# New order tables for the five engines of an attention-and-convolution kernel on eight cores

## The chip, the cores and the metric

One Trainium2 chip, eight cores, all running the same program on their own four images of a batch of 32. Each core has TensorE (PE in the rows), VectorE (DVE), ScalarE (ACT), GpSimd (POOL), SyncE (SP, which here only issues DMAs), an SBUF of 128 partitions that the engines share, and a PSUM that TensorE writes and VectorE and ScalarE also use. The metric is the device time of the slowest core in microseconds (us).

## What is computed

An image is 56 x 56 pixels of 96 channels, float32. The program applies an outlook attention and a depthwise convolution, each behind a group norm over 32 groups of three channels, and each added onto what it was given. Cut to what matters:

```
v      = gn(x) @ W_v                                   # 96 x 96
a      = mean over 2x2 of gn(x) @ W_a                  # 28x28 windows, 12 heads, 9 x 9 logits
a      = softmax(a * scale, over the 9 source taps)
out    = einsum('bnpqk,bnpkd->bnpqd', a, v_patches)    # 9 outputs from 9 neighbours, per window and head
y      = fold(out) @ W_o + b_o                         # overlapping 3x3 patches added
x      = x + y
x      = x + depthwise_conv3x3(gn(x), sign(w))         # per channel
```

## The kernel before, in words

**Images and halves.** Each core has images 0 to 3. Image 0 (`SHARED`) does not get products of its own: its twelve heads ride, four each, as extra partitions on images 1 to 3. Its second stage, the convolution, comes last, under the number 4 (`TAIL`). Each image's attention is worked in two halves (0 upper, 1 lower), so a step is named kind:image.half.piece: `mul:2.1.3` is the step `mul` of image 2, lower half, piece 3.

**Front of a half.** `in` transposes the image (TensorE), `ga0`, `sq0`, `gb0`, `norm0` make the first group norm, `pa` and `pb` pool 2 x 2 pixels, `log` are nine logit matmuls (L1184), `logr` takes a logit piece out of PSUM (L626, L628). Then the softmax, over an array `att` of 108 partitions: `max` (L1086), `sub` (minus the maximum, L596), `exp` (ScalarE, L976), `sum` (L1092), `inv` (reciprocal, L1098), `up` (ScalarE, L981), `mul` (times the inverse, L604), `high` (a cast to float16, L635 on ScalarE, L637 on VectorE) and `low` (what the cast lost, again float16, L613). `sub`, `mul` and `low` come in thirds of a half (pieces 0, 3, 6; 108x1260 elements, or 108x1008) or in ninths; both GpSimd and VectorE can run them, and `pa`, `pb`, too. `high` is VectorE's or ScalarE's.

**Moving the weights.** SyncE copies the finished float16 parts to the `stack` from which TensorE reads them: 12 DMAs a part by the step `stack` (L742, L747). Image 0's parts go to HBM first (`stash`, L756) and come back with the later images (`xstack`, L772, L778). `low` may not overwrite a part that is still being moved: it waits for the DMA of the half before.

**Products.** Images 1 to 3 have 64 products each, and these are the kernel's long middle. A product is: TensorE spreads a weight over its channels into PSUM (`bcast`, L1208, two buffers `bc0`, `bc1`); VectorE multiplies it with the values (`product`, L1111, four buffers `prod`); TensorE adds two halves of it to `acc` through W_o (`add`, L1226). GpSimd may add the two halves ahead (`pre`, L885); TensorE's `add` then needs one matmul fewer. ScalarE takes `acc` out (`yout`, L989, L997).

**Convolution.** Its group norm is `ga1`, `sq1` (ScalarE, L969), `gb1`, `gb1r` (L954), `norm1` (GpSimd, L854 to L856) and `centre` (L876 to L878). `rim` (L715, L718) writes the normalized image into the padded buffer XP, of which there is one: it waits until the image before has been convolved. An image is seven strips of eight rows. VectorE's strips are eight `tap` steps in PSUM (L1121) behind ScalarE's `ctr` (L1012); GpSimd's are eight `ptap` steps (L892), each behind ScalarE's `signed` (L1027); TensorE's are `conv` and `join`, of images 3 and 4 only. `out` and `store` take the strips away.

**What sets the order.** Nothing is scheduled by a program at run time: five tables at L85 to L230 (SYNC, TENSOR, SCALAR, VECTOR, GPSIMD) list the steps that each engine runs, in that order and written out by hand. An engine takes its next step, waits on semaphores until what the step needs is done, and runs it; whatever stands behind it waits too. A step may be named in one engine's table or in another's, where both have code for it.

## Time and profile before

| | us |
|---|---|
| median of three runs | 501.83 (501.5 to 504.63) |
| the profiled execution | 501.41 |
| its span on the slowest core (core 2) | 499.6 |
| TensorE busy | 461.7 (92%) |
| VectorE busy | 442.5 (89%) |
| GpSimd busy | 378.6 (76%) |
| ScalarE busy | 288.1 (58%) |

The span is what lies between the core's first and last instruction; 1.8 us of the execution's time lie around it. Spans of the eight cores run from 494.6 to 499.6 us. Times below are counted from the span's start. The products of image 1 begin at 101 us and those of image 3 end at 438, so the kernel has a start of 101 us, a middle of 337 and a tail of 61.

### The profile page before, as it was taken

Reading aid. Unit: us, or ns where it says so; the run is one execution under the profiler, and the core shown is the slowest. Engines: PE = TensorE matmul, PEld = TensorE weight load, DVE = VectorE, ACT = ScalarE, POOL = GpSimd, SP = SyncE. Lnnn points to the kernel's source line nnn. Section 1 sums busy time; section 2 is a strip of 40 time slices with the busy share of each in tenths; the row PEclk is TensorE's granted clock in tenths of the full one; section 3 lists DMA queues with packets and bytes.
Section 4 is the critical chain, followed back from the end, with each engine's and each line's share of the span. In section 5 each row is a group of like instructions: output and inputs, shape, how many; then the busy total and the mean of one; then the engine's idle time right before and its main releaser. Section 6 shows DMA issues by size and latency. Waiting matters only on the chain.

```text
span 499.6 us, 6214 instructions; the slowest of 8 cores (494.6 to 499.6 us)
## 1 busy us (share of the span) xinstructions
PE 461.7 (92%) x1906; PEld 258.1 (52%) x1906; DVE 442.5 (89%) x490; ACT 288.1 (58%) x462; POOL 378.6 (76%) x324
## 2 busy tenths in 40 slices
PE   5899897997998999999999989999999999999983
PEld 3765654553543455444554545555546554454542
DVE  4489996899896899999888999999999999985993
ACT  4789985991543775655655353416216533159884
POOL 5357995697779598589779989868757956727895
PEclk9899997999998999999999999999999999999997
DMA  7614374400378704205340065006810000000122
GB/s 159 190 31 113 98 196 109 114 28 0 65 86 115 114 6 101 52 0 50 60 97 1 1 101 135 28 0 99 159 25 14 14 16 28 16 0 14 56 69 83
DMA packets 23736, 33.00 MB, mean 66 GB/s; under 512 B 3368, under 2 KB 22112, under 8 KB 23672
## 3 DMA queue, kind: packets, MB, share of 16 engines
q1 hardware_dynamic: 23704, 32.62, 31.6%
q8 instruction: 15, 0.25, 0.2%
q14 instruction: 17, 0.14, 0.1%
HBM read 11.82 MB, written 9.49 MB: 43 GB/s over the span
## 4 chain that ended last, share of the span: by engine, by line
PE 52%; POOL 16%; DVE 11%; issue 9%; ACT 5%; DMA 4%; SPq 1%; POOLq 0%; ACTq 0%; DVEq 0%
PE acc L1226 24%; PE bc L1208 11%; POOL home L892 7%; PE side L1184 4%; DVE prod L1111 4%; PE side L1192 3%; POOL part L613 3%; PE acc L1224 3%; DMA part_stash<-part 3%; POOL att L604 2%; PE bc L1184 2%; PE acc L1274 2%; DVE top L1092 2%; PE side L1157 2%; POOL prod L885 2%
## 5 line engine op out<-in xcount | busy, mean ns | idle before, releaser
L1226 PE MATMUL acc<-prod,wo 128*128 128x392 f32 x524 | 196.2, 497 | 2.3 <-POOL prod L885 2.3
L1111 DVE TENSOR_TENSOR prod<-bc,VAL 128x784 f32<-128x784 f32 x192 | 180.2, 962 | 15.0 <-PE bc L1208 11.0
L885 POOL TENSOR_TENSOR prod<-prod 128x392 f32<-128x392 f32 x122 | 126.8, 1050 | 55.9 <-DVE prod L1111 55.7
L1226 PEld LDWEIGHTS acc<-prod,wo 128*128 128x128 f32 x524 | 96.3, 190 | 61.8 <-POOL prod L885 10.7
L1208 PE MATMUL bc<-stack,sel 128*128 128x392 f16 x432 | 100.6, 337 | 10.1 <-DVE prod L1111 9.0
L1208 PEld LDWEIGHTS bc<-stack,sel 128*128 128x128 f16 x432 | 39.7, 98 | 77.3 <-DVE prod L1111 30.0
L1121 DVE SCALAR_TENSOR_TENSOR strip<-XP,taps,strip 96x448 f32<-96x448 f32 x98 | 66.5, 678 | 7.2 <-ACT strip L1012 6.1
L613 POOL TENSOR_TENSOR part<-att,part 108x1260 f16<-108x1260 f32 (+3 forms) x24 | 62.9, 2633 | 6.7 <-ACT part L635 3.1
L626 ACT ACTIVATE att<-side,ba 108x392 f32<-108x392 f32 (+1 forms) x48 | 45.1, 981 | 28.6 <-PE side L1184 27.5
L892 POOL TENSOR_TENSOR home<-home,signed 96x448 f32<-96x448 f32 x48 | 54.9, 1146 | 7.5 <-ACT signed L1027 3.9
L604 POOL TENSOR_TENSOR att<-att,top 108x504 f32<-108x504 f32 (+3 forms) x28 | 47.3, 1705 | 8.2 <-ACT top L981 7.9
L596 POOL TENSOR_TENSOR att<-att,top 108x1260 f32<-108x1260 f32 (+3 forms) x29 | 52.1, 1813 | 1.1 <-DVE top L1086 1.1
L1184 PE MATMUL side<-pooled,wa 96*108 96x392 f32 (+1 forms) x108 | 46.6, 531 | 4.0 <-ACT att L626 3.2
L635 ACT ACTIVATE part<-att 108x1260 f16<-108x1260 f32 (+1 forms) x15 | 35.6, 2381 | 9.2 <-POOL att L604 8.6
L976 ACT ACTIVATE att<-att 108x1260 f32<-108x1260 f32 (+1 forms) x24 | 29.0, 1216 | 13.4 <-POOL att L596 12.0
L1086 DVE TENSOR_REDUCE top<-att 108x140 f32<-108x1260 f32 (+1 forms) x24 | 33.1, 1410 | 1.1 <-ACT att L626 1.1
L1092 DVE TENSOR_REDUCE top<-att 108x140 f32<-108x1260 f32 (+1 forms) x24 | 33.5, 1404 | 0.6 <-ACT att L976 0.6
L1274 PEld LDWEIGHTS acc<-idn 96*96 96x96 f32 x268 | 30.6, 172 | 5.5 <-issue 5.5
L1274 PE MATMUL acc<-idn 96*96 96x112 f32 x268 | 32.7, 270 | 0.0
L1192 PE MATMUL side<-XN,wv 96*96 96x392 f32 (+1 forms) x64 | 28.1, 542 | 2.1 <-DVE VAL L637 1.2
L1184 PEld LDWEIGHTS side<-pooled,wa 96*108 96x108 f32 x108 | 18.0, 181 | 19.5 <-ACT att L626 9.0
L1027 ACT ACTIVATE signed<-XP,taps 96x448 f32<-96x448 f32 x32 | 21.0, 662 | 12.1 <-POOL home L892 11.9
(119 smaller groups left out, 581.6 us busy)
## 6 DMA issues: line engine op xcount, KB each, us to landing
tok_in<-in_x SPq DMA_DIRECT2D x35, 168.0 KB, 3.7
stack<-part SPq DMA_DIRECT2D x18, 275.3 KB
out<-tok_out SPq DMA_DIRECT2D x28, 168.0 KB, 2.1
stack<-part SPq DMA_DIRECT2D x18, 256.9 KB
part_stash<-part SPq DMA_DIRECT2D x6, 275.3 KB
stack<-part_stash SPq DMA_DIRECT2D x6, 275.3 KB
part_stash<-part SPq DMA_DIRECT2D x6, 256.9 KB
stack<-part_stash SPq DMA_DIRECT2D x6, 256.9 KB
```

The costliest lines, as they stand in the source:

```text
L596: ins.tensor_tensor(att[b][:, c, :], att[b][:, c, :], over_taps(top[b][:, c]), ALU.subtract).then_inc(done(engine, step), 1)
L604: ins.tensor_tensor(att[b][:, c, :], att[b][:, c, :], over_taps(top[b][:, c]), ALU.mult).then_inc(done(engine, step), 1)
L613: ins.tensor_tensor(low, a4(i, h)[:, :, r], high, ALU.subtract).then_inc(done(engine, step), 1)
L626: ins = nc.scalar.activation(to, source, ACT.Identity, scale=1.0 if scale is None else scale, bias=bias)
L885: nc.gpsimd.tensor_tensor(p[:, 0, :], p[:, 0, :], p[:, 1, :], ALU.add).then_inc(done("gpsimd", ("pre",)), 1)
L892: nc.gpsimd.tensor_tensor(y, y, signed[:, pool_taps.index((i, part, n)) % 2, :, :], ALU.add).then_inc(done("gpsimd", ("ptap",)), 1)
L1111: nc.vector.tensor_tensor(prod[:, slot_no(i, g) % PRODUCTS, :, :].rearrange("c a (i j) -> c a i j", j=WIN), b, v, ALU.mult).then_inc(done( ...
L1121: nc.vector.scalar_tensor_tensor(home(i)[:, rows_of_strip(part), :] if last else y, around(i, part, t), sg[:, t:t + 1], y, ALU.mult, ALU.a ...
L1184: nc.tensor.matmul(bank[0:QN, 0:ROWS[h] * WIN], wa[:, k, :, :], pooled[:, 0:ROWS[h], :], start=True, stop=True).then_inc(done("tensor", (" ...
L1208: last = nc.tensor.matmul(banks(i, g)[0:LANES, a, 0:UNIT], sel[:, which, :], stack[h][:, qi, ki * TAPS + kj, si:si + HALF, sj:sj + WIN], s ...
L1226: last = nc.tensor.matmul(acc[0:LANES, 0:UNIT], wo[:, :], prod[:, slot_no(i, g) % PRODUCTS, a, :], start=False, stop=s == LAST[c] and a == ...
L1274: nc.tensor.matmul(bank[0:CH, 0:moving.shape[-1]], idn[0:CH, 0:CH], moving, start=True, stop=True).then_inc(done("tensor", ("warm",)), 1)
```

## The change

No function changes. The five tables are replaced by others, three lines shorter, so that every line of code behind them stands three lower in the changed kernel (L1111 becomes L1108). Of image 1's upper half `sub`, `mul` and `low` now come in thirds, where they came in ninths; image 0's upper half stays in ninths.

Steps that go from one engine to another, by the number in each table: VectorE 480 steps to 481 (`logr` 12 to 20, `mul` 8 to 11, `low` 12 to 10, `sub` 7 to 6, `high` 9 to 7, `rim` 5 to 4, `join` 3 to 2, `Vr` 10 to 9, `pb` 4 to 3, `pa` 1 to 0); GpSimd 276 to 269 (`pre` 122 to 131, `mul` 28 to 19, `sub` 29 to 24, `low` 24 to 20, `pa` 7 to 8, `pb` 4 to 5); ScalarE 370 to 367 (`logr` 60 to 52, `high` 15 to 17, `rim` 3 to 4, `join` 1 to 2, `Vr` 22 to 23). TensorE runs 174 warming steps in place of 151. All else is order. Two lines of SYNC, and the end of GPSIMD, as they read before and after:

```diff
 SYNC = """
-load:0.1 load:0.6 load:0.5 load:0.0 load:0.3 load:0.2 load:0.4 setup:0.1 load:1.1 load:1.6 load:1.5 setup:0.0
+load:0.1 load:0.6 load:0.0 load:0.5 load:0.4 load:0.3 load:0.2 setup:0.0 load:1.1 load:1.6 load:1.5 setup:0.1
...
 GPSIMD = """
...
-pre:3.34 ptap:2.2.5 pre:3.35-37 ptap:2.2.6 pre:3.38 ptap:2.2.7 pre:3.40-43 pre:3.45-58 pre:3.60-63 norm1:3 centre:3
-ptap:3.2.0-6 norm1:4 ptap:3.2.7 centre:4 ptap:3.5.0-7 ptap:4.2.0-7 ptap:4.5.0-7
+ptap:2.2.4-5 pre:3.45 ptap:2.2.6 pre:3.46-47 ptap:2.2.7 pre:3.48-58 pre:3.60-62 norm1:3 centre:3 norm1:4 ptap:3.2.0-7
+ptap:3.5.0-2 centre:4 ptap:3.5.3-7 ptap:4.2.0-7 ptap:4.5.0-7
```

(`setup:0.0` brings the group matrix `grp` and weights, `setup:0.1` what is needed later.) ScalarE's table has, between the last `yout` of image 3 and the first `signed` of its GpSimd strip, these steps that it did not have there before: `ctr:2.5`, `ctr:3.4`, two `outr` more, `ga1r:4`, `sq1:4.0-1` and `gb1r:4`; and its `ctr:2.6` now stands behind `gb1r:3`, where it stood ahead of `sq1:3`.

**First place: around the 32nd product of image 1.** In the rows, `att0`, `top0` and `part1` belong to the softmax of image 2's upper half, and `bc`, `VAL`, `prod` to image 1's products. A row of VectorE that reads `L613` or `L610` is `low`, `L604` or `L601` is `mul`, `L1086` and `L1083` `max`, `L1092` and `L1089` `sum`. VectorE before:

```order
L1111 TENSOR_TENSOR prod<-bc1,VAL0 128x784
L1086 TENSOR_REDUCE top0<-att0 108x140
L1092 TENSOR_REDUCE top0<-att0 108x140
L1098 RECIPROCAL top0<-top0 108x140
L1092 TENSOR_REDUCE top0<-att0 108x140
L604 TENSOR_TENSOR att0<-att0,top0 108x1260
L1111 TENSOR_TENSOR prod<-bc0,VAL1 128x784
L1111 TENSOR_TENSOR prod<-bc1,VAL1 128x784
L1092 TENSOR_REDUCE top0<-att0 108x140
L1111 TENSOR_TENSOR prod<-bc0,VAL1 128x784
L1111 TENSOR_TENSOR prod<-bc1,VAL1 128x784
L1111 TENSOR_TENSOR prod<-bc0,VAL1 128x784
```

VectorE of the change:

```order
L1089 TENSOR_REDUCE top0<-att0 108x140
L1095 RECIPROCAL top0<-top0 108x140
L1108 TENSOR_TENSOR prod<-bc0,VAL1 128x784
L1108 TENSOR_TENSOR prod<-bc1,VAL1 128x784
L1108 TENSOR_TENSOR prod<-bc0,VAL1 128x784
L1108 TENSOR_TENSOR prod<-bc1,VAL1 128x784
L610 TENSOR_TENSOR part1<-att0,part0 108x9x5x28
L1108 TENSOR_TENSOR prod<-bc0,VAL1 128x784
L1108 TENSOR_TENSOR prod<-bc1,VAL1 128x784
L601 TENSOR_TENSOR att0<-att0,top0 108x1260
L1108 TENSOR_TENSOR prod<-bc0,VAL1 128x784
L1108 TENSOR_TENSOR prod<-bc1,VAL1 128x784
```

The `mul` ahead of two products with `VAL1` is gone, and six products further a `low` and a `mul` stand between products, two products apart. GpSimd there, with its `pre` (L885, L882), `mul`, `low` and the four small steps of a `norm0`, before:

```order
L885 TENSOR_TENSOR prod<-prod 128x392 x2
L613 TENSOR_TENSOR part1<-att0,part0 108x9x5x28
L885 TENSOR_TENSOR prod<-prod 128x392
L854 TENSOR_TENSOR stats<-numbers,stats 96x1
L855 TENSOR_TENSOR stats<-stats,numbers 96x1
L856 TENSOR_TENSOR stats<-stats 96x1
L864 TENSOR_TENSOR stats<-stats,numbers 96x1
L604 TENSOR_TENSOR att0<-att0,top0 108x1260
L885 TENSOR_TENSOR prod<-prod 128x392 x4
```

GpSimd of the change:

```order
L882 TENSOR_TENSOR prod<-prod 128x392 x3
L851 TENSOR_TENSOR stats<-numbers,stats 96x1
L852 TENSOR_TENSOR stats<-stats,numbers 96x1
L853 TENSOR_TENSOR stats<-stats 96x1
L861 TENSOR_TENSOR stats<-stats,numbers 96x1
L882 TENSOR_TENSOR prod<-prod 128x392 x4
L610 TENSOR_TENSOR part1<-att0,part0 108x9x5x28
L882 TENSOR_TENSOR prod<-prod 128x392 x2
L601 TENSOR_TENSOR att0<-att0,top0 108x1260
```

The `low` and the `mul` of GpSimd now stand behind three and four `pre` steps, each of which waits for a product of VectorE.

**Second place: behind the last product.** VectorE's `product` of image 3 ends, and its taps of image 2 (`home1`) and the `rim` of image 3 (L718, L715, from `home2`) follow. Before:

```order
L1111 TENSOR_TENSOR prod<-bc0,VAL1 128x784
L1121 SCALAR_TENSOR_TENSOR strip<-XP,taps,strip 96x448
L1111 TENSOR_TENSOR prod<-bc1,VAL1 128x784
L1121 SCALAR_TENSOR_TENSOR strip<-XP,taps,strip 96x448 x4
L1121 SCALAR_TENSOR_TENSOR home1<-XP,taps,strip 96x448
L1121 SCALAR_TENSOR_TENSOR strip<-XP,taps,strip 96x448 x7
L1121 SCALAR_TENSOR_TENSOR home1<-XP,taps,strip 96x448
L718 TENSOR_SCALAR XP<-home2,stats 96x28x56 x2
L1121 SCALAR_TENSOR_TENSOR strip<-XP,taps,strip 96x448 x7
```

VectorE of the change:

```order
L1108 TENSOR_TENSOR prod<-bc0,VAL1 128x784
L1118 SCALAR_TENSOR_TENSOR strip<-XP,taps,strip 96x448
L1108 TENSOR_TENSOR prod<-bc1,VAL1 128x784
L1118 SCALAR_TENSOR_TENSOR strip<-XP,taps,strip 96x448 x4
L1118 SCALAR_TENSOR_TENSOR home1<-XP,taps,strip 96x448
L1118 SCALAR_TENSOR_TENSOR strip<-XP,taps,strip 96x448 x7
L1118 SCALAR_TENSOR_TENSOR home1<-XP,taps,strip 96x448
L1118 SCALAR_TENSOR_TENSOR strip<-XP,taps,strip 96x448 x7
L1118 SCALAR_TENSOR_TENSOR home1<-XP,taps,strip 96x448
L715 TENSOR_SCALAR XP<-home2,stats 96x28x56 x2
L1118 SCALAR_TENSOR_TENSOR acc<-XP,taps,acc 96x448 x2
```

Between the last product and the `rim` there are now three strips' ends (rows with `home1`) and 21 taps, where there were two and 13. GpSimd's tail, from the `centre` of image 3 (L876 to L878, L873 to L875) on, before:

```order
L876 TENSOR_TENSOR centre<-taps,stats 96x1
L877 TENSOR_TENSOR centre<-centre,numbers 96x1
L878 TENSOR_TENSOR centre<-taps,stats 96x1
L892 TENSOR_TENSOR home2<-home2,signed 96x448 x7
L854 TENSOR_TENSOR stats<-numbers,stats 96x1
L855 TENSOR_TENSOR stats<-stats,numbers 96x1
L856 TENSOR_TENSOR stats<-stats 96x1
L892 TENSOR_TENSOR home2<-home2,signed 96x448
L876 TENSOR_TENSOR centre<-taps,stats 96x1
L877 TENSOR_TENSOR centre<-centre,numbers 96x1
L878 TENSOR_TENSOR centre<-taps,stats 96x1
L892 TENSOR_TENSOR home2<-home2,signed 96x448 x8
```

GpSimd of the change:

```order
L873 TENSOR_TENSOR centre<-taps,stats 96x1
L874 TENSOR_TENSOR centre<-centre,numbers 96x1
L875 TENSOR_TENSOR centre<-taps,stats 96x1
L851 TENSOR_TENSOR stats<-numbers,stats 96x1
L852 TENSOR_TENSOR stats<-stats,numbers 96x1
L853 TENSOR_TENSOR stats<-stats 96x1
L889 TENSOR_TENSOR home2<-home2,signed 96x448 x11
L873 TENSOR_TENSOR centre<-taps,stats 96x1
L874 TENSOR_TENSOR centre<-centre,numbers 96x1
L875 TENSOR_TENSOR centre<-taps,stats 96x1
L889 TENSOR_TENSOR home2<-home2,signed 96x448 x5
```

The `norm1` of image 4 (`stats`), which stood behind seven `ptap` steps, now stands ahead of the first.

## Rows read from the trace of the kernel before

**Rows 1.** The page's first part: busy time of each engine, share of the span.
```profile
PE 461.7 (92%) x1906; PEld 258.1 (52%) x1906; DVE 442.5 (89%) x490; ACT 288.1 (58%) x462; POOL 378.6 (76%) x324
```
**Rows 2.** Stretches: length, busy time (instructions) by engine, clock, DMA share, GB/s.
```profile
0.00:101.00 101.00, 86.61 (x490) 58.61 (x490) 79.44 (x79) 79.49 (x138) 68.34 (x75) 0.95 0.49 125
101.00:173.10 72.10, 65.71 (x231) 34.49 (x229) 62.46 (x56) 37.84 (x55) 59.42 (x31) 0.98 0.48 69
...
sum 499.60, PE 461.68 PEld 258.14 DVE 442.48 ACT 288.10 POOL 378.55; mean PE 57.71 PEld 32.27 DVE 55.31 ACT 36.01 POOL 47.32
```
**Rows 3.** One stretch alone, from product 1.32 to the last product; same columns.
```profile
173.10:438.10 265.00, 257.73 (x983) 138.54 (x983) 256.19 (x290) 124.43 (x183) 208.82 (x174) 1.00 0.25 48
```
**Rows 4.** VectorE's instructions from 173.1 to 438.0, by shape.
```profile
L604 DVE TENSOR_TENSOR att<-att,top 108x1260 f32<-108x1260 f32 x3 | 9.5, 3180 | 0.0
L596 DVE TENSOR_TENSOR att<-att,top 108x1008 f32<-108x1008 f32 x1 | 4.1, 4066 | 0.0
L628 DVE TENSOR_SCALAR att<-side,ba 108x392 f32<-108x392 f32 x4 | 3.7, 925 | 0.8 <-PE side L1184 0.6 <-POOL part L613 0.2
L1121 DVE SCALAR_TENSOR_TENSOR strip<-XP,taps,strip 96x448 f32<-96x448 f32 x73 | 49.4, 677 | 1.3 <-ACT strip L1012 0.9
L1098 DVE RECIPROCAL top<-top 108x140 f32<-108x140 f32 x9 | 9.0, 1005 | 0.0
L718 DVE TENSOR_SCALAR XP<-home,stats 96x1568 f32<-96x1568 f32 x2 | 2.8, 1398 | 0.9 <-issue 0.9
L637 DVE COPY VAL<-side 96x392 f32<-96x392 f32 x2 | 1.1, 550 | 0.0
L637 DVE CAST part<-att 108x1260 f16<-108x1260 f32 x2 | 3.1, 1541 | 0.0
L613 DVE TENSOR_TENSOR part<-att,part 108x1260 f16<-108x1260 f32 x1 | 3.0, 3047 | 0.0
```
**Rows 5.** Timeline, VectorE and GpSimd: start, length, instruction (idle before).
```profile
140.14 0.97 DVE L1111 TENSOR_TENSOR prod<-bc,VAL 128x784 f32<-128x784 f32 x1 [0.78 <-PE bc L1208]
141.03 3.05 DVE L637 CAST part<-att 108x1260 f16<-108x1260 f32 x1
144.89 1.41 DVE L637 CAST part<-att 108x1260 f16<-108x1260 f32 x1
149.19 2.42 DVE L613 TENSOR_TENSOR part<-att,part 108x1260 f16<-108x1260 f32 x1 [0.24 <-DMA part_stash<-part]
170.30 1.45 DVE L604 TENSOR_TENSOR att<-att,top 108x1260 f32<-108x1260 f32 x1
...
140.49 2.36 POOL L604 TENSOR_TENSOR att<-att,top 108x1260 f32<-108x1260 f32 x1
142.82 1.98 POOL L885 TENSOR_TENSOR prod<-prod 128x392 f32<-128x392 f32 x1
```
**Rows 6.** Timeline at the end of the start: ScalarE, TensorE, VectorE.
```profile
77.76 2.47 ACT L635 ACTIVATE part<-att 108x1260 f16<-108x1260 f32 x1 [2.31 <-POOL att L604]
81.12 2.95 PE L1184 MATMUL side<-pooled,wa 96*108 96x392 f32 x4 [2.80 <-ACT att L626]
...
80.25 4.56 DVE L613 TENSOR_TENSOR part<-att,part 108x504 f16<-108x504 f32 x4 [1.74 <-ACT part L635]
88.05 0.56 DVE L588 TENSOR_TENSOR pooled<-pc 96x392 f32<-96x392 f32 x1 [3.23 <-PE side L1184]
99.64 1.47 DVE L1092 TENSOR_REDUCE top<-att 108x140 f32<-108x1260 f32 x1 [0.40 <-ACT att L976]
101.02 1.85 DVE L1111 TENSOR_TENSOR prod<-bc,VAL 128x784 f32<-128x784 f32 x2
```
**Rows 7.** Chain that ended last, in order of time: start, length, what.
```profile
1.65 0.43 SPq L732
9.45 4.47 DMA grp<-group
136.58 12.51 DMA part_stash<-part
169.54 1.32 PE acc L1226 x4
```
**Rows 8.** Timeline behind the last product, by engine: VectorE, ScalarE, GpSimd, TensorE.
```profile
437.13 0.97 DVE L1111 TENSOR_TENSOR prod<-bc,VAL 128x784 f32<-128x784 f32 x1
442.43 5.01 DVE L1121 SCALAR_TENSOR_TENSOR strip<-XP,taps,strip 96x448 f32<-96x448 f32 x7 [0.85 <-ACT strip L1012]
448.41 2.10 DVE L718 TENSOR_SCALAR XP<-home,stats 96x1568 f32<-96x1568 f32 x2 [0.26 <-POOL stats L856]
...
456.35 1.59 ACT L969 ACTIVATE squared<-home,stats 96x1568 uint8<-96x1568 f32 x1
...
451.99 6.24 POOL L892 TENSOR_TENSOR home<-home,signed 96x448 f32<-96x448 f32 x5 [1.43 <-ACT signed L1027]
464.70 30.72 POOL L892 TENSOR_TENSOR home<-home,signed 96x448 f32<-96x448 f32 x24
...
495.56 0.87 PE L1165 MATMUL side<-idn,home 96*112 96x96 f32 x4 [2.95 <-POOL home L892]
```

More of the change, by code:

```diff
@@ new lines @@
+sum:1.1.1 product:1.8 inv:1.1.1 product:1.9 mul:0.1.3 product:1.10-11 sum:1.1.2 product:1.12-13 inv:0.1.2
+product:1.14-15 sum:1.1.0 product:1.16 inv:1.1.0 product:1.17 inv:1.1.2 low:0.1.6 product:1.18 logr:2.0.8
+product:1.19-22 high:1.1.1 product:1.23-24 logr:2.0.1 product:1.25-26 low:1.1.6 logr:2.0.5 product:1.27-28 pb:2.1
+max:2.0.0 product:1.29-30 max:2.0.1-2 product:1.31 sum:2.0.0 inv:2.0.0 sum:2.0.1 inv:2.0.1 product:1.32-35 low:2.0.0
+product:1.36-37 mul:2.0.3 product:1.38-39 logr:2.1.7 product:1.40-42 sum:2.0.2 product:1.43 inv:2.0.2 pb:3.0
```

258 lines of the change are left out of this document (125 added, 133 removed).

## The prediction

> **What bounds the kernel now.** I read the page's busy shares first: TensorE is busy for 92% of the span and VectorE for 89% [rows 1], both too near the end for either to be the bound of the whole. So I cut the span at products. In the start, up to 101 us, no engine is above 87 of 101 us [rows 2]: this is a chain, not an engine. From the 33rd product of image 1 (product 1.32, at 173.1) to the end of the last, which I call P (438.1), TensorE is busy for 257.7 of 265.0 us and VectorE for 256.2 [rows 3]. They take turns as the bound, and VectorE idles there for 265.0 - 256.2 = 8.8 us. Behind P comes a tail of 61.5 us, in which one thing runs nearly without a break to the end: GpSimd's `ptap` steps, 24 of them in 30.72 us, to 495.42, and TensorE's last transposes start at 495.56 [rows 8].
>
> The view that matters most is VectorE by shape [rows 4], held against single rows of the timeline [rows 5]. A cast of 1260 elements took 1.41 us at 144.89, and 3.05 at 141.03, where GpSimd had begun a `mul` of 2.36 at 140.49 that ended at 142.85; the cast ended 1.23 later, nearly a free cast's length. A `mul` of VectorE took 1.45 at 170.30 with nothing on GpSimd, and 3.18 in the mean of three in the middle. GpSimd's `pre` behind its `mul` was slow as well, 1.98. So the two engines hold each other up, whoever comes second. I call this a collision and price it by the excess over a free row: three `mul` 3 x (3.18 - 1.45) = 5.2, two casts 2 x (1.54 - 1.41) = 0.3, a `low` 3.05 - 2.42 = 0.6, a `sub` of 1008 elements 4.07 - 0.8 x 1.45 = 2.9 (an estimate: 1008 is 0.8 of 1260, and `sub` is priced as `mul`), two `rim` copies 2 x (1.40 - 1.05) = 0.7 by the tail's pair of 2.10 [rows 8]. That is 9.7 us in nine steps, 1.08 each, the only large sum that the change can take from the middle.
>
> The Trainium skill ("SBUF — State Buffer", section "Who interferes with whom") calls this an exclusive lock on a port pair: whoever issues first holds it for the whole instruction; VectorE's casts in their two-port modes and its instructions with two SBUF inputs want it, its reductions do not. The trace agrees in the cast above, 3.05 against 1.41. By that rule a `low` or `mul` of 1260 elements on VectorE, two inputs from SBUF, still locks GpSimd out and is locked out by it; it speaks against moving more of them to VectorE, which is rival C below.
>
> **The start, to the first product.** Five things change.
> (1) `setup:0.0`, with `grp`, goes ahead of three loads of image 1, each 0.43 to issue. The chain spends 4.47 us on that DMA [rows 7]; I take back 1.2.
> (2) VectorE idles for 3.23 us at 84.8, waiting for logits of half 0.1. What is late there is ScalarE: its cast waits 2.31 for a GpSimd `mul`, the `logr` steps stand behind the cast, and TensorE waits 2.80 for them [rows 6]. In the change those `mul` are VectorE's thirds, and `pb:0.1` comes earlier, so I let this gap go, -3.2, and keep VectorE's short ones.
> (3) `sum:0.1.2` (1.47) moves behind a product and `pb:1.1` (0.56) goes to GpSimd [rows 6]: -2.0.
> (4) VectorE's work from its first logits to the last `low` of half 1.0 grows by about 3.4. The `low` of image 1 come out nearly even (three thirds by 2.42 [rows 5] against six ninths by 4.56/4 = 1.14 [rows 6], with two ninths of image 0 less); two `mul` thirds take the place of a ninth and image 0 adds one; two `sub` thirds take the place of three ninths; two `logr` come (0.93 each), two `Vr` and a `pb` go (0.55 each) [rows 4]. These are estimates by free rows.
> (5) Beside the last thirds GpSimd has nothing left to run, which I enter as one collision less, -1.1; and the `sub` of half 0.1 is a shorter third, -0.4.
> Sum: -1.2 - 3.2 - 2.0 + 3.4 - 1.1 - 0.4 = -4.5. Bounds: 0, if the gap only moves, and -7, if most of (4) hides in it as well.
>
> **Products 1.0 to 1.31: nothing.** What ends last there is a chain of image 0's parts: a DMA of 12.51 us to HBM, on which `low:1.1` waits before it may overwrite a part [rows 7]. The same steps stand in the same order in the change, so the distance from the first product to 1.32, 72 us [rows 2], stays. The `pre` and `logr` moved there hide behind it; if that chain grew short, VectorE's 62.5 busy us of 72.1 would be next.
>
> **Product 1.32 to P.** VectorE's steps by free rows and means [rows 4, 5]: four `low` thirds for one, 3 x 2.42 = +7.3; seven `logr` for four, 3 x 0.93 = +2.8; one `mul` of 1008 elements more, +1.2; a `Vr` and a `pb`, +1.1; a larger `sub`, +0.3; a `rim` and an `inv` less, -2.1; eight taps less, which now come behind P, 8 x 0.68 = -5.4. Sum +5.2.
> Collisions: 13 steps (four `low`, four `mul`, two casts, a `sub`, a `pb`, a `rim`) instead of nine. But the order puts them where GpSimd's next step needs a product that comes later on VectorE: at the first place shown with the change, GpSimd's `low` stands behind four `pre`, and VectorE's `low` and `mul` two products apart. I take 0.3 each, near the casts' 0.13 and far below the mean of 1.08: 13 x 0.3 = 3.9 against 9.7, -5.8. Idle time, 8.8, shrinks a little, -1.1 (an eighth of it, a choice). Sum: 5.2 - 5.8 - 1.1 = -1.7.
> TensorE gains more: eight `pre` more lie in this stretch, each saves one of two matmuls, half of the 1.32 that four take [rows 7], -5.3, so it would be busy for 252.4. VectorE, at 256.2 - 0.6 = 255.6, is the bound then, and TensorE's gain buys nothing. Bounds: -8.9 (no collision left, half of the idle time gone: 5.2 - 9.7 - 4.4) and +9.5 (13 x 1.08 = 14.0, idle as before).
>
> **The tail.** XP must be free of image 2's taps before the `rim` of image 3 may enter it. Behind P stand 21 taps instead of 13: eight by 5.01/7 = 0.72, and one more handover of 0.85 to ScalarE's next strip [rows 8], +6.6; so the two `rim` copies end not at 448.41 + 2.10 = 450.5, P + 12.4, but at about P + 18.7. The first `ptap` stood at 451.99, P + 13.9. ScalarE now runs two `sq1:4` (1.59 each) and `gb1r:4` ahead of the first `signed`, and GpSimd `norm1:4` ahead of the first `ptap`, so I put it at P + 20.7, +6.8. In return the 32 `ptap` run without holes: before they took 495.42 - 451.99 = 43.4, now 32 x 1.28 (30.72/24) plus 0.75 for a `centre` = 41.8, -1.6. Tail: +5.2. Bounds +3.5 (`sq1:4` hidden ahead of the `rim`: first `ptap` at P + 19.0) and +6.8 (the holes stay).
>
> **Sum.** -4.5 + 0 - 1.7 + 5.2 = -1.0 against the profiled execution's own 501.41 (span 499.6 and 1.8 around it): 500.4. That execution lies 0.4 below the median of the runs, 501.83; the difference decides nothing here.
>
> **Rivals.** About 1% (5 us) is what a measurement of this kernel can tell from no change.
> B, faster: the turns are so well set that no collision is left and half of the idle time goes: -4.5 - 8.9 + 5.2 = -8.2, 493.2. For it: nearly all the excess sits in four steps, `mul` and `sub` [rows 4], which a few places mend. Against it: GpSimd is busy for 208.8 of 265.0 us in the middle [rows 3], so a step of 2.4 on VectorE seldom finds it free.
> C, slower: the moved thirds collide as before, 1.08 each: -4.5 + 9.5 + 5.2 = +10.2, 511.6. It decides from 0.68 a step on: then the middle is 5.2 - 9.7 + 13 x 0.68 = +4.3 and the whole +5. For it: the four `low` and four `mul` are of the kinds that collided at 0.6 and 1.73 before. Against it: GpSimd's long steps now wait for products at the places shown.
> D, slower, the change not doing what it says: the turn becomes a wait. Where GpSimd stands still for a product behind VectorE's third, its `pre` comes late, TensorE's add too, and VectorE waits for a buffer: 0.78 a step by the nearest idle row, that ahead of 140.14 [rows 5], 13 x 0.78 = 10.1 in place of 9.7 of collisions, so 5.2 + 0.4 = +5.6, and the whole -4.5 + 5.6 + 5.2 = +6.3, 507.7. Against it: four `prod` buffers lie between.
>
> **Chances.** The forecast 0.50, its own range 496.5 to 505.5; B 0.28, C 0.13, D 0.09. So faster 0.28, same 0.50, slower 0.22. The range from 492 to 509 leaves out C and the lower end of B, about 2 in 10.
>
> **What would show it.** First product near 96.5 (before 101.0), and VectorE's gap at 85 gone. From 1.32 to P 263.3. VectorE's `low` and `mul` of 1260 elements at 2.4 to 2.8 and 1.5 to 1.9 in the mean; nearer 3.5 and 3.2 is C; near 2.4 and 1.45 with less than 5 us of idle time is B, and those with over 14 us of it is D. First `ptap` 20.7 behind P, and the last one's end 62.5 behind P (before 57.3). What would make the forecast wrong is the start above all: its five terms partly cancel, and a second gap in place of the first would take the whole 4.5 back.

## The result, and the profile after

The changed kernel takes 511.55 us (510.84 to 514.16) against 501.7 for the kernel before: 1.0192 times as long, with a 95% interval of 1.014 to 1.0244. That is slower, and outside the range of 492 to 509. In a second measurement it took 511.73 against 500.29, 1.0255 [1.0205, 1.0305]. Ratios here and below are estimated from fast executions alone, and need not be the quotient of the two medians beside them. The slowest core of its profiled execution is core 5, with a span of 509.7 us.

The two executions differ by core as well as by kernel, so the first view to make is one of stages, with the median over the eight cores in place of one core. Each step was found in the trace by its place in its engine's table. All values are us; P is the end of the last product.

| median of eight cores (lowest to highest) | before | after | forecast for after |
|---|---|---|---|
| start of product 1.0 | 101.2 (100.6–102.0) | 102.0 (100.1–105.3) | 96.5 |
| product 1.0 to product 1.32 | 69.8 (67.4–72.1) | 72.9 (71.4–73.6) | as before |
| product 1.32 to P | 265.0 (264.9–265.2) | 266.0 (261.3–268.0) | 263.3 |
| P to the end of the `rim` copies of image 3 | 12.4 | 18.8 | 18.7 |
| P to the first `ptap` | 13.9 | 21.2 | 20.7 |
| P to the end of the last `ptap` | 57.3 | 62.5 | 62.5 |
| product 1.0 to the end of `high:0.1.2` | 30.0 | 35.9 | not named |

The stages lose 0.8, 3.1, 1.0 and 5.2 us, 10.1 together. Only the tail went as forecast. The 0.8 of the start is about what one order shows from run to run: medians of 101.7 to 102.4 in seven runs with the new start, 101.1 to 101.7 in three with the old one. The page's busy times are those of core 1 (span 509.6):

```profile
PE 467.7 (92%) x1934; PEld 265.6 (52%) x1934; DVE 455.5 (89%) x491; ACT 287.8 (56%) x459; POOL 368.0 (72%) x317
```

The stretches of the windows view, on core 5 (columns as in [rows 2]; 101.7 is product 1.0, 175.0 product 1.32, 443.0 is P; the last two rows are two pieces of the third):

```profile
0.00:101.70 101.70, 87.65 (x510) 60.90 (x510) 79.79 (x71) 78.07 (x138) 57.59 (x64) 0.95 0.49 126
101.70:175.00 73.30, 65.96 (x227) 34.63 (x226) 69.29 (x59) 39.35 (x52) 58.35 (x31) 0.95 0.40 61
175.00:443.00 268.00, 255.28 (x960) 135.36 (x959) 258.08 (x290) 121.73 (x180) 212.49 (x179) 0.99 0.25 48
...
270.00:280.00 10.00, 7.67 (x26) 3.52 (x23) 10.00 (x7) 6.72 (x9) 7.65 (x6) 0.99 0.01 2
280.00:290.00 10.00, 9.24 (x24) 4.85 (x25) 7.32 (x10) 1.40 (x2) 3.83 (x4) 0.66 0.00 0
```

Against [rows 2]: VectorE's busy time behind product 1.0 rose from 62.46 of 72.1 us to 69.29 of 73.3. Against [rows 3]: TensorE's busy time in the middle fell from 257.73 to 255.28, VectorE's rose from 256.19 to 258.08. VectorE by shape in the middle, which answers [rows 4]:

```profile
L610 DVE TENSOR_TENSOR part<-att,part 108x1260 f16<-108x1260 f32 x4 | 14.4, 3606 | 0.0
...
L601 DVE TENSOR_TENSOR att<-att,top 108x1260 f32<-108x1260 f32 x3 | 5.8, 1949 | 0.0
...
L593 DVE TENSOR_TENSOR att<-att,top 108x1260 f32<-108x1260 f32 x1 | 1.7, 1716 | 0.0
L601 DVE TENSOR_TENSOR att<-att,top 108x1008 f32<-108x1008 f32 x1 | 1.4, 1431 | 0.0
```

`mul` (L601) came down from 3.18 to 1.95 in the mean and `sub` (L593) from 4.07 to 1.72: the turns work. `low` (L610) has a mean of 3.61, which was the mark of rival C, but one single step makes it: the four took 2.75, 2.43, 6.83 and 2.41. The timeline of VectorE, GpSimd and TensorE around it:

```profile
273.00 6.83 DVE L610 TENSOR_TENSOR part<-att,part 108x1260 f16<-108x1260 f32 x1
...
271.38 1.99 POOL L882 TENSOR_TENSOR prod<-prod 128x392 f32<-128x392 f32 x2
273.34 1.12 POOL L889 TENSOR_TENSOR home<-home,signed 96x448 f32<-96x448 f32 x1
274.44 3.21 POOL L610 TENSOR_TENSOR part<-att,part 108x1260 f16<-108x1260 f32 x1
282.69 1.01 POOL L882 TENSOR_TENSOR prod<-prod 128x392 f32<-128x392 f32 x1 [5.04 <-DVE prod L1108]
...
280.76 0.83 PE L1205 MATMUL bc<-stack,sel 128*128 128x392 f16 x2 [3.09 <-DVE prod L1108]
```

`low:3.0.6` began on VectorE while the second `pre` ran, and got next to nothing done until GpSimd had finished that `pre`, a `ptap` and `low:3.0.3` (277.65); it ended 2.18 later, nearly a free `low`'s length. All products wait behind it, so TensorE idled for 3.09, and its granted clock was 0.66 in the ten us from 280 (the window above), where it was 0.99 in the ten before. On core 3 of the same execution the step went through at the first change of GpSimd's step and took 2.57; there 1.32 to P took 261.3, on the other seven cores 264.5 to 268.0.

The same stands a second time, behind product 1.9, where this kernel's VectorE runs `mul:0.1.3`, of image 0. VectorE, GpSimd, ScalarE:

```profile
118.42 5.77 DVE L601 TENSOR_TENSOR att<-att,top 108x1008 f32<-108x1008 f32 x1
...
116.55 2.36 POOL L593 TENSOR_TENSOR att<-att,top 108x1260 f32<-108x1260 f32 x1
118.87 1.92 POOL L601 TENSOR_TENSOR att<-att,top 108x1008 f32<-108x1008 f32 x1
120.77 2.35 POOL L593 TENSOR_TENSOR att<-att,top 108x1260 f32<-108x1260 f32 x1
...
124.27 2.03 ACT L632 ACTIVATE part<-att 108x1008 f16<-108x1008 f32 x1 [4.07 <-DVE att L601]
```

A `mul` of 1008 elements that takes 1.43 free (the row by shape above) took 5.77, since three steps of GpSimd ran one behind the other, to 123.12. ScalarE's `high` waited 4.07 for it. This `mul` belongs to the chain through image 0's parts [rows 7], and the later `high:0.1.2` in the table of stages is that chain's delay. TensorE is touched too: from 120 to 135 us it is busy for 10.3 to 11.5 of the 15 us on the eight cores, at a granted clock of 0.77 on six of them and 0.89 on two, where the kernel before has 13.8 and 1.00 on every core.

The start, VectorE and GpSimd, in answer to [rows 6]:

```profile
33.00 2.27 DVE L593 TENSOR_TENSOR att<-att,top 108x504 f32<-108x504 f32 x1
...
58.68 4.40 DVE L593 TENSOR_TENSOR att<-att,top 108x1260 f32<-108x1260 f32 x2
...
90.73 3.95 DVE L1083 TENSOR_REDUCE top<-att 108x112 f32<-108x1008 f32 x3 [0.99 <-ACT att L623]
94.59 2.59 DVE L593 TENSOR_TENSOR att<-att,top 108x1008 f32<-108x1008 f32 x1
...
101.66 1.86 DVE L1108 TENSOR_TENSOR prod<-bc,VAL 128x784 f32<-128x784 f32 x2 [0.31 <-PE bc L1205]
...
89.76 1.01 POOL L585 TENSOR_TENSOR pooled<-pc 96x392 f32<-96x392 f32 x1 [15.67 <-PE side L1181]
```

VectorE's gap of 3.23 is down to 0.99, but the work ahead of it ends later: VectorE's last `low` of half 1.0 ends at 89.7 instead of 84.8 and the last `logr` of half 0.1 at 90.6 instead of 88.9 (medians of the cores). `sub` collided: a ninth took 2.27 where 0.67 was to be had (35.72 us), two thirds 4.40, and the third of half 0.1 2.59. GpSimd stood idle for 15.67 ahead of its step at 89.76.

The tail, VectorE, GpSimd and TensorE, in answer to [rows 8]:

```profile
442.04 0.97 DVE L1108 TENSOR_TENSOR prod<-bc,VAL 128x784 f32<-128x784 f32 x1 [0.25 <-PE acc L1223]
...
453.90 5.01 DVE L1118 SCALAR_TENSOR_TENSOR strip<-XP,taps,strip 96x448 f32<-96x448 f32 x7 [0.85 <-ACT strip L1009]
459.72 2.10 DVE L715 TENSOR_SCALAR XP<-home,stats 96x1568 f32<-96x1568 f32 x2
...
464.17 4.24 POOL L889 TENSOR_TENSOR home<-home,signed 96x448 f32<-96x448 f32 x3
...
479.23 26.32 POOL L889 TENSOR_TENSOR home<-home,signed 96x448 f32<-96x448 f32 x21
...
505.70 0.87 PE L1162 MATMUL side<-idn,home 96*112 96x96 f32 x4 [4.39 <-POOL home L889]
```

The `rim` copies end at 461.82, P + 18.8, and the `ptap` steps run with no hole of a us from 464.17 to 505.55.

### The profile page after: what moved, and what is told of

It reads as the page before. It is cut to its first block, busy times and chain, and to the rows that moved or that the text cites. A ratio compares the mean times of both kernels' runs of the same rounds, so it can differ in the third digit from the quotient of the medians.

```text
span 509.6 us, 6261 instructions; the slowest of 8 cores (503.4 to 509.7 us)
## 1 busy us (share of the span) xinstructions
PE 467.7 (92%) x1934; PEld 265.6 (52%) x1934; DVE 455.5 (89%) x491; ACT 287.8 (56%) x459; POOL 368.0 (72%) x317
## 4 chain that ended last, share of the span: by engine, by line
PE 58%; DVE 14%; issue 8%; POOL 8%; ACT 4%; SPq 3%; DMA 2%; POOLq 0%; DVEq 0%; ACTq 0%
PE acc L1223 23%; PE bc L1205 10%; DVE prod L1108 5%; PE side L1181 5%; POOL home L889 5%; PE side L1189 3%; PE acc L1221 3%; PE side L1154 3%; PE acc L1271 3%; PE bc L1181 3%; PE bc L1250 2%; ACT att L623 2%; DVE top L1083 2%; DVE top L1089 2%; DVE strip L1118 1%
## 5 line engine op out<-in xcount | busy, mean ns | idle before, releaser
L1223 PE MATMUL acc<-prod,wo 128*128 128x392 f32 x506 | 191.4, 502 | 1.1 <-POOL prod L882 0.9
L1108 DVE TENSOR_TENSOR prod<-bc,VAL 128x784 f32<-128x784 f32 x192 | 180.5, 964 | 9.7 <-PE bc L1205 8.1
L882 POOL TENSOR_TENSOR prod<-prod 128x392 f32<-128x392 f32 x131 | 137.1, 1062 | 45.7 <-DVE prod L1108 45.2
L610 POOL TENSOR_TENSOR part<-att,part 108x1260 f16<-108x1260 f32 (+3 forms) x20 | 52.4, 2636 | 10.9 <-ACT part L632 7.9
L623 ACT ACTIVATE att<-side,ba 108x392 f32<-108x392 f32 (+1 forms) x41 | 38.7, 980 | 34.4 <-PE side L1181 34.2
L632 ACT ACTIVATE part<-att 108x1260 f16<-108x1260 f32 (+1 forms) x17 | 41.1, 2427 | 16.0 <-DVE att L601 5.7
L601 POOL TENSOR_TENSOR att<-att,top 108x1260 f32<-108x1260 f32 (+3 forms) x19 | 39.9, 2105 | 13.1 <-ACT top L978 13.1
L593 POOL TENSOR_TENSOR att<-att,top 108x1260 f32<-108x1260 f32 (+3 forms) x24 | 46.6, 1954 | 3.1 <-DVE top L1083 3.0
L973 ACT ACTIVATE att<-att 108x1260 f32<-108x1260 f32 (+1 forms) x24 | 29.0, 1215 | 22.2 <-POOL att L593 20.7
L1271 PEld LDWEIGHTS acc<-idn 96*96 96x96 f32 x286 | 34.6, 184 | 4.8 <-issue 4.8
L1271 PE MATMUL acc<-idn 96*96 96x112 f32 x286 | 36.2, 282 | 0.0
L1083 DVE TENSOR_REDUCE top<-att 108x140 f32<-108x1260 f32 (+1 forms) x24 | 33.2, 1406 | 1.4 <-ACT att L623 1.4
L1089 DVE TENSOR_REDUCE top<-att 108x140 f32<-108x1260 f32 (+1 forms) x24 | 33.5, 1404 | 0.0
L1154 PE MATMUL side<-idn,tok_in 112*96 112x112 f32 x140 | 23.7, 314 | 6.7 <-DMA tok_in<-in_x 6.0
L610 DVE TENSOR_TENSOR part<-att,part 108x1260 f16<-108x1260 f32 (+1 forms) x10 | 27.9, 2810 | 0.0
## 6 DMA issues: line engine op xcount, KB each, us to landing
stack<-part SPq DMA_DIRECT2D x18, 275.3 KB
part_stash<-part SPq DMA_DIRECT2D x6, 275.3 KB
stack<-part_stash SPq DMA_DIRECT2D x6, 275.3 KB
```

Source lines behind the costliest of these rows:

```text
L593: ins.tensor_tensor(att[b][:, c, :], att[b][:, c, :], over_taps(top[b][:, c]), ALU.subtract).then_inc(done(engine, step), 1)
L610: ins.tensor_tensor(low, a4(i, h)[:, :, r], high, ALU.subtract).then_inc(done(engine, step), 1)
L623: ins = nc.scalar.activation(to, source, ACT.Identity, scale=1.0 if scale is None else scale, bias=bias)
L882: nc.gpsimd.tensor_tensor(p[:, 0, :], p[:, 0, :], p[:, 1, :], ALU.add).then_inc(done("gpsimd", ("pre",)), 1)
L1108: nc.vector.tensor_tensor(prod[:, slot_no(i, g) % PRODUCTS, :, :].rearrange("c a (i j) -> c a i j", j=WIN), b, v, ALU.mult).then_inc(done( ...
L1223: last = nc.tensor.matmul(acc[0:LANES, 0:UNIT], wo[:, :], prod[:, slot_no(i, g) % PRODUCTS, a, :], start=False, stop=s == LAST[c] and a == ...
```

## The experiments

Ratios are against the kernel before, on the same chip; stage times are medians of the eight cores. The changed kernel's own second measurement stands first, as the measure of what another set of runs does to it (511.73, 1.0255; its stages are within 0.8 of the first in each row).

> The changed kernel unchanged, as the reference of this group, since the times of one kernel differ by a fraction of a per cent from chip to chip. Both theories: 1.019 of the kernel before, 509 to 512 us; GpSimd holds VectorE's low:3.0.6 for over 6 us on most cores.

### Which stage the loss is in

Three hybrids: the old order up to a point, the new one behind it (h1, h2), or the reverse (h3). The joints in VectorE's table:

```diff
 VECTOR, h1: old order ahead of product 1.0
-sum:0.1.0-1 inv:0.1.0 product:1.0-1 sum:0.1.2 product:1.2-4
+sum:0.1.1 sum:0.1.0 inv:0.1.1 sum:0.1.2 inv:0.1.0 product:1.0-4
...
 VECTOR, h2: old order up to product 1.32
-product:1.31 sum:2.0.0 inv:2.0.0 sum:2.0.1 inv:2.0.1 product:1.32-35
+product:1.31 max:2.0.2 sum:2.0.0 inv:2.0.0 sum:2.0.1 mul:2.0.0 inv:2.0.1 product:1.32-35
...
 VECTOR, h3: old order from product 3.32
-product:3.31 tap:1.6.4-5 product:3.32 tap:1.6.6 product:3.33-34 tap:1.6.7 rim:2.0 product:3.35-36 tap:2.0.0
+product:3.31 tap:1.6.4-7 rim:2.0 tap:2.0.0-4 product:3.32 tap:2.0.5-6 product:3.33 tap:2.0.7
```

> Each engine's old order up to the first product (what had begun by 101 us in the kernel before), and from there the new order. mul:0.1.3 is then GpSimd's again, done before the first product. Theory H: the start gives back its 0.9 us and the chain to product 1.32 the 3 to 4 us of the held mul: 506.5 to 508. If the start's own order is all that the old start gives back: 510.5.

> Each engine's old order up to product 1.32 of image 1 (what had begun by 173 us in the kernel before), then the new order. Stage sums from the two traces: start +0.9, products to 1.32 +2.9, the middle +1.2, tail +5.2, on the median core. The first two go: 511.5 - 3.8 = 507.7. If the new order of the middle leans on the new start (its low and mul of image 2 begin earlier), the middle loses as well: 510 or more.

> The changed kernel up to product 3.32 of image 3 (what had begun by 393 us), from there the order of before on all engines: 13 taps behind the last product, and ScalarE's sq1:4 and GpSimd's norm1:4 behind the first ptap. Taps that the new order has not yet done by then come ahead of product 3.32 in a bunch. Theory T (the tail of 5.2 us is the eight taps moved behind the last product): the last product comes 4 to 6 us later than in e0_after and the tail is 5 shorter, so the time is the same within 1.5 us: the taps only change sides. Theory O (the order of sq1:4 and norm1:4 makes the tail): the tail is 5 shorter without the last product coming later, and the time falls by 4 to 5.

h1: 505.65, 1.0116 [1.0073, 1.0158]. Product 1.0 comes no earlier (102.4, where `inv:0.1.0` now stands ahead of it too), but 1.0 to 1.32 takes 65.8 instead of 72.9. So the loss that is tied to the start's order is paid behind product 1.0, not ahead of it. h2: 511.59, 1.0217 [1.0169, 1.0266]. 1.0 to 1.32 is 69.6, as before, but the middle takes 269.2: the new middle leans on what the new order has done ahead of it, and a hybrid with a joint there prices nothing cleanly. h3: 516.0, 1.0327 [1.0302, 1.0353], a miss: the tail is the old one (57.3) but 1.32 to P takes 275.3. The taps only change sides of P, and ahead of it they cost 9.3 for the 5.2 that the tail saves. In h3 they stand in a bunch at product 3.32, and not where the kernel before spreads them, so it shows only that this way of putting them back does not pay.

### The long hold in the middle

```diff
 GPSIMD
-pre:2.21-22 ptap:1.2.2 low:3.0.3 pre:2.25 ptap:1.2.3
+pre:2.21-22 ptap:1.2.2 pre:2.25 low:3.0.3 ptap:1.2.3
```

> The changed kernel with one GpSimd step moved: low:3.0.3 stands behind pre:2.25, which needs a product that VectorE runs only after its own low:3.0.6. Theory H (VectorE's third was held off by GpSimd steps that stood ready one behind the other): low:3.0.6 falls from 6.8 us to 2.5 to 4, the stretch from product 2.0 to 2.32 from a median of 67.5 over the cores to about 63, and the time from 511.5 to 507 to 508.5. Theory W (it is the work added to VectorE that costs, whoever holds whom up): the stall only changes its place, the time stays within 510.5 to 512.

509.39, 1.0189 [1.0155, 1.0224], against 1.0255 for the unedited kernel in its second measurement and 1.0192 in its first: in the whole time that can't be told from nothing beside the one, and is 0.7% beside the other, with intervals that overlap; 507 to 508.5 us was expected. The stage tells more: 1.32 to P takes 263.9 instead of 266.0, and `low:3.0.6` took 2.59 to 2.63 on all eight cores. VectorE, then GpSimd:

```profile
274.54 2.63 DVE L610 TENSOR_TENSOR part<-att,part 108x1260 f16<-108x1260 f32 x1
...
272.89 2.04 POOL L882 TENSOR_TENSOR prod<-prod 128x392 f32<-128x392 f32 x2
274.85 3.28 POOL L889 TENSOR_TENSOR home<-home,signed 96x448 f32<-96x448 f32 x1
```

The third step of the row, now a `pre` that needs a product from behind this `low`, can't be ready; and with that the `ptap` ahead of it, which was ready, waited for VectorE (3.28 instead of 1.12).

### The chain behind product 1.0

One core of e1 happens to answer this without an edit. On core 0 `mul:0.1.3` began just ahead of GpSimd's next step, at 120.44 against 120.52, and was not held. VectorE, then GpSimd:

```profile
120.44 1.21 DVE L601 TENSOR_TENSOR att<-att,top 108x1008 f32<-108x1008 f32 x1
...
118.19 2.38 POOL L593 TENSOR_TENSOR att<-att,top 108x1260 f32<-108x1260 f32 x1
120.52 2.92 POOL L601 TENSOR_TENSOR att<-att,top 108x1008 f32<-108x1008 f32 x1
```

There `high:0.1.2` ends 30.5 behind product 1.0 and product 1.32 comes at 67.4; on the other seven cores of the same execution, with a `mul` of 5.74 to 5.77, at 35.3 to 36.0 and at 71.2 to 73.8. TensorE's granted clock from 120 to 135 us is 1.00 on core 0 and 0.77 to 0.89 on the seven. So the hold is worth about 4 to 6 us of this stage, what the clock takes with it included. It is one core of one execution.

e2 takes one step out of the row in which `mul:0.1.3` was held; e3 adds to e2 an order of ScalarE that lets the next step of the chain pass.

```diff
 GPSIMD, e2
-low:0.1.0 sub:1.1.6 mul:1.1.3 sub:1.1.0 low:0.1.3 mul:0.1.6
+low:0.1.0 sub:1.1.6 low:0.1.3 mul:1.1.3 sub:1.1.0 mul:0.1.6
...
 SCALAR, e3, beside e2
-exp:1.1.0 yout:1.0.0 up:0.1.2 high:0.1.2
+exp:1.1.0 up:0.1.2 yout:1.0.0 high:0.1.2
```

> The changed kernel with GpSimd's low:0.1.3 moved ahead of its mul:1.1.3 and sub:1.1.0, so that GpSimd must stop for VectorE's mul:0.1.3 after one step instead of three. Theory H: mul:0.1.3 falls from 5.77 us to 1.2 to 2.0, the chain of image 0's parts starts 3 to 4 us earlier, product 1.32 comes at 171 to 172 us on the median core instead of 175, and the time falls to 507.5 to 509. Theory W: product 1.32 moves by less than 1 us and the time stays within 510.5 to 512.

> The changed kernel with two moves: GpSimd's mul:1.1.3 and sub:1.1.0 behind its low:0.1.3 (as in e2), and ScalarE's up:0.1.2 ahead of yout:1.0.0. In e2 the held mul:0.1.3 fell to 1.5 us and inv:0.1.2 came 5 us earlier, but up:0.1.2 came only 1.4 earlier, since ScalarE waited in yout:1.0.0, which needs the 13th add. Theory S (two waits one behind the other on one chain): now high:0.1.2 ends 31 to 33 us behind product 1.0 (35.9 in the change), product 1.32 comes 70 to 71.5 behind it (73.8), and the time falls by 2 to 3 us against e0_after. Theory D (the DMA of the stash sets the distance whatever comes before): high:0.1.2 comes earlier, product 1.32 does not.

Both missed. e2: 513.23, 1.0257 [1.0213, 1.0301]; `mul:0.1.3` took 1.54 instead of 5.75 and `inv:0.1.2` came 5 us earlier, but `up:0.1.2` only 1.4. e3: 515.47, 1.028 [1.0202, 1.0357]. The expectation of e3 puts e2's lateness down to `yout:1.0.0`; the trace does not. In both, ScalarE stood in `exp:1.1.0`, ahead of `yout` and `up`, and waited for GpSimd's `sub:1.1.0`, which e2's own edit had put later. ScalarE of e2, core 2, whose product 1.0 is at 104.8; `exp`, then `yout`:

```profile
132.24 1.25 ACT L973 ACTIVATE att<-att 108x1260 f32<-108x1260 f32 x1 [6.94 <-POOL att L593]
133.40 0.60 ACT L986 ACTIVATE home<-acc,bo 128x392 f32<-128x392 f32 x1
```

`high:0.1.2` ended 34.4 and 33.8 behind product 1.0, and product 1.32 came at 72.6 and 72.5. These two runs put a new wait in place of the hold and do not price it.

e5 puts the steps of image 0's softmax ahead of the products again, as the kernel before has them, and gives `mul:0.1.3` back to GpSimd:

```diff
 VECTOR
-inv:0.1.0 product:1.0-1 sum:0.1.2 product:1.2-4 max:1.1.1 product:1.5 max:1.1.0 product:1.6-7 inv:0.1.1 max:1.1.2
-sum:1.1.1 product:1.8 inv:1.1.1 product:1.9 mul:0.1.3 product:1.10-11
+inv:0.1.1 sum:0.1.2 product:1.0-1 inv:0.1.0 product:1.2-4 max:1.1.1 product:1.5 max:1.1.0 product:1.6-7 max:1.1.2
+sum:1.1.1 product:1.8 inv:1.1.1 product:1.9-11
 SCALAR
-logr:1.1.2 up:0.1.0 logr:1.1.4
+up:0.1.1 logr:1.1.2 up:0.1.0 logr:1.1.4
...
 GPSIMD
-sub:0.1.6 pre:1.0-1
+sub:0.1.6 mul:0.1.3 pre:1.0-1
```

> The changed kernel with the softmax of image 0's lower half put back ahead of the products, as before: VectorE's inv:0.1.1 and sum:0.1.2 stand ahead of product 1.0 and inv:0.1.0 behind product 1.1, mul:0.1.3 is GpSimd's again, ahead of pre:1.0, and ScalarE's up:0.1.1 ahead of logr:1.1.2. Theory S (the steps that the change took from the start come back on the chain of image 0's parts): product 1.0 comes 0.5 to 1.5 us later, but high:0.1.2 ends 29 to 31 us behind it instead of 35.9 and product 1.32 comes 67 to 70 behind it instead of 73.8; the time falls by 3 to 5 us against the change. Theory D (the old order of the whole start is needed, as in h1): product 1.32 stays at 72 or more behind product 1.0.

507.56, 1.011 [1.0081, 1.014]. Product 1.0 is 0.4 later than in the changed kernel, `high:0.1.2` ends 29.4 behind it and product 1.32 comes at 67.6 instead of 72.9. GpSimd, ScalarE and VectorE of core 4, whose product 1.0 is at 103.83:

```profile
103.43 1.93 POOL L601 TENSOR_TENSOR att<-att,top 108x1008 f32<-108x1008 f32 x1 [2.85 <-ACT top L978]
...
122.70 2.05 ACT L632 ACTIVATE part<-att 108x1008 f16<-108x1008 f32 x1
...
144.78 1.35 DVE L634 CAST part<-att 108x1008 f16<-108x1008 f32 x1 [1.68 <-DMA part_stash<-part]
```

`mul:0.1.3` runs 15 us earlier than at 118.42 and ScalarE's `high` no longer waits for it. The cast of half 1.1 even waits 1.68 for the DMA, as VectorE's `low` did for 0.24 in the kernel before [rows 5]: the chain is the bound again, not VectorE. TensorE is busy for all 15 us from 120 to 135 on every core, at a granted clock of 1.00. Having these steps behind the products was worth 0.4 ahead of product 1.0, less than the cores differ by, and cost 5.3 behind it; the core of e1 above says that the hold of `mul:0.1.3` makes nearly all of that.

e7 joins e1 and e5.

> e5 and e1 together, on the changed kernel: the softmax of image 0's lower half ahead of the products, and GpSimd's low:3.0.3 behind pre:2.25. If the two losses are separate they add: product 1.32 at 67 to 69.5 us behind product 1.0 (73.8 in the change), product 1.32 to the last product 263 to 264.5 us (266), and 6 to 7.5 us less than the change, 1.005 to 1.008 of before. If one hides the other: 1.010 or more.

505.78, 1.0053 [1.0035, 1.0071]: product 1.32 comes at 67.0, the middle takes 263.8. The two causes add, and with them the changed kernel's loss of 1.9% to 2.5% falls to 0.5%. What is left is the start and the tail.

### The start

TensorE's `gb0:2` waits 1.71 in the start for ScalarE's `inr:3.0`, which stands behind two `exp`. e8 moves it ahead of them.

```diff
 SCALAR
-inr:3.1 sq0:2.0 inr:3.5 sq0:2.1 up:0.0.2 pnorm:0.1 normed:1.0 exp:1.0.0 exp:1.0.2 inr:3.0 exp:1.0.1
+inr:3.1 inr:3.0 sq0:2.0 inr:3.5 sq0:2.1 up:0.0.2 pnorm:0.1 normed:1.0 exp:1.0.0 exp:1.0.2 exp:1.0.1
```

> The changed kernel with one step of ScalarE moved: inr:3.0 ahead of exp:1.0.0, so that TensorE's gb0:2 and the values V:1.0 behind it need not wait for exp:1.0.2. Theory C (the start is longer because the logits of half 0.1 begin late: log:0.1.0 at 76.8 in the change against 69.9 before): log:0.1.0 begins at 72 to 74.5, VectorE's gap of 1.5 us ahead of the first logr of 0.1 goes, and product 1.0 comes 1 to 2.5 us earlier on the median core. Theory V (VectorE's added thirds set the start): log:0.1.0 comes earlier, product 1.0 by less than 0.7.

515.15, 1.0237 [1.0202, 1.0271]: nothing gained, and neither theory met. `gb0:2` starts at 60.7 with no wait (62.8 in the changed kernel), but the next wait grows: `V:1.0.1` now stands 2.67 for `gb0r:2`, which ScalarE has behind `exp:1.0.1`, where it stood 0.71:

```profile
65.11 1.79 PE L1189 MATMUL side<-XN,wv 96*96 96x448 f32 x4 [2.67 <-ACT spill L951]
```

The logits of half 0.1 start at 77.5 (76.7 in the changed kernel, 69.9 before). Product 1.0 to 1.32 took 76.6 here, 3.7 more than in the changed kernel, and why was not followed. Whether the logits' lateness or VectorE's added work sets the start's length, this run does not decide.

### The tail

b1 is h1 and e1 together, the base of the next three. b2 gives strip 5 of image 2, eight of the taps behind P, to GpSimd, and puts `inv:0.1.0` behind product 1.1. b3 lets ScalarE and GpSimd begin the first `ptap` ahead of image 4's group norm; it also leaves out eight of TensorE's warming steps and puts VectorE's `rim:4.0` behind `tap:3.0.7`. b4 moves `gb1:4` one step up; e6 is b3's order on the changed kernel, all its taps kept.

```diff
 VECTOR, b2
-tap:2.4.3-7 tap:2.5.0-7 tap:2.6.0-7 rim:3.0-1
+tap:2.4.3-7 tap:2.6.0-7 rim:3.0-1
 SCALAR, b3 and e6
-ctr:3.4 oadd:4.3 outr:2.5 ga1r:4 sq1:4.0-1 outr:2.6 pctr:3.2 gb1r:4 signed:3.2.0
+pctr:3.2 signed:3.2.0 oadd:4.3 signed:3.2.1 outr:2.5 pctr:3.5 signed:3.2.2 ctr:3.4
...
 GPSIMD, b3 and e6
-norm1:4 ptap:3.2.0-7
+ptap:3.2.0-6 norm1:4 ptap:3.2.7
 TENSOR, b3 and e6
-gb1:4 conv:3.1.0 conv:3.3.0 conv:3.1.1-2
+conv:3.1.0 conv:3.3.0 conv:3.1.1-2 gb1:4
 TENSOR, b4
-conv:3.1.1-2 gb1:4
+conv:3.1.1 gb1:4 conv:3.1.2
```

> Old order up to the first product, new order from there, with GpSimd's low:3.0.3 behind pre:2.25: h1 and e1 together. If the two losses are separate, h1's 505.65 of 500.07 falls by e1's 2.1 us from product 1.32 to the last: 1.007 to 1.009 of before, about 503.5 on that chip. If they hang together, it stays at 1.0116.

> b1_start_and_low with two more moves: inv:0.1.0 behind product 1.1, and strip 2.5 of the convolution taken from VectorE (eight taps, ctr:2.5) to GpSimd (eight ptap between the pre of image 3's last 16 products, signed and pctr on ScalarE). Theory T (the tail is as long as VectorE's taps behind the last product make it): the rims end 12.5 to 13.5 us behind the last product instead of 18.8, the tail is 5 to 6 shorter, the last product comes up to 2 later for the pre that are held up, and the time is 0.995 to 1.001 of before. Theory O (the order of sq1:4 and norm1:4 makes the tail): the rims come earlier and the first ptap does not.

> b2_strip_to_pool, in whose profile the rims ended 13.4 us behind the last product and the first ptap still began at 21.5, with the tail's order turned round: ScalarE's pctr:3.2 and the first signed ahead of ctr:3.4 and sq1:4, GpSimd's norm1:4 behind ptap:3.2.6, gb1:4 behind conv:3.1.2 on TensorE, rim:4.0 behind tap:3.0.7 on VectorE. Theory L (two waits of about one length lie over each other in the tail, the taps ahead of the rims and sq1:4 ahead of the first signed; each alone keeps the first ptap where it is): the first ptap now begins 14.5 to 16 behind the last product and the time falls by 4 to 6.5 us against b2, to 0.995 to 1.000 of before. If the ptap lose in holes what they gain at the start, the first ptap comes early and the last one's end no more than 2 us earlier.

> b3_tail_order with TensorE's gb1:4 one convolution earlier (behind conv:3.1.1). In b3 the first ptap came 6.6 us earlier than in b2, as theory L had it, and 6.3 of it went into a hole ahead of norm1:4, which waited for gb1:4 behind two convolutions. Theory L: the hole falls to under 1 us, the last ptap ends 56 to 58 us behind the last product (62.5 in the change), and the time is 0.996 to 1.001 of before.

> The changed kernel with the same turn of the tail's order alone, its 21 taps behind the last product kept. Theory L: the rims still end 18.8 us behind the last product, the first ptap begins 20 to 20.5 behind it (21.1 in the change), and the time stays within 1.5 us of the change. If the order of sq1:4 and norm1:4 alone made the tail, the first ptap would begin before the rims end plus 1, and the time fall by 4 or more.

| | time, us | ratio | `rim` end, P + | first `ptap`, P + | last `ptap` end, P + |
|---|---|---|---|---|---|
| b1 | 504.48 | 1.0069 [1.0032, 1.0105] | 18.8 | 21.2 | 62.4 |
| b2 | 506.64 | 1.0078 [1.006, 1.0097] | 13.4 | 21.5 | 62.7 |
| b3 | 507.9 | 1.0104 [1.0083, 1.0125] | 13.4 | 14.9 | 63.6 |
| b4 | 505.6 | 1.0059 [1.0031, 1.0088] | 13.4 | 14.9 | 61.3 |
| e6 | 521.2 | 1.0359 [1.0329, 1.0388] | 18.8 | 19.3 | 70.4 |

b2 came out as its theory O has it, and teaches most here: the `rim` copies end 5.4 earlier, and the first `ptap` not at all. ScalarE and GpSimd of b2, whose lines stand four higher (L970 is `sq1`, L1028 `signed`, L893 `ptap`):

```profile
453.97 1.60 ACT L970 ACTIVATE squared<-home,stats 96x1568 uint8<-96x1568 f32 x1
...
455.76 1.60 ACT L970 ACTIVATE squared<-home,stats 96x1568 uint8<-96x1568 f32 x1
...
458.52 0.66 ACT L1028 ACTIVATE signed<-XP,taps 96x448 f32<-96x448 f32 x1
...
459.73 10.61 POOL L893 TENSOR_TENSOR home<-home,signed 96x448 f32<-96x448 f32 x8
```

XP was ready at 451.7; ScalarE reached the first `signed` at 458.52, behind image 4's two `sq1`, and GpSimd the first `ptap` behind `norm1:4`. The order alone holds the `ptap` steps as long as the taps do. With that order turned too (b3), the first `ptap` comes 6.6 earlier, and the gain is lost within the row:

```profile
461.91 1.14 POOL L893 TENSOR_TENSOR home<-home,signed 96x448 f32<-96x448 f32 x1 [1.01 <-ACT signed L1028]
...
469.36 0.19 POOL L855 TENSOR_TENSOR stats<-numbers,stats 96x1 f32<-96x1 f32 x1 [6.31 <-ACT spill L955]
```

`norm1:4` waits 6.31 for `gb1r:4`, and so for `gb1:4`, which TensorE has behind its first `conv` steps of image 3. These rows are of the slowest core, where the granted clock was 0.83 in the 20 us from P + 14; on the four cores that had 1.00 there the hole is 3.05 to 3.06. One step further up (b4) it is 0.80, and 1.4 of the 6.6 is kept. With all taps left (e6) the first `ptap` gains 1.9 and the end loses 7.9: `oadd:4.3`, which image 4's `ga1` needs, now stands behind the first `signed`, which waits for the taps. TensorE stood idle for 5.20 ahead of that `ga1`, and its granted clock in the 20 us from P + 14 was 0.74 to 0.83, where the changed kernel has 1.00 on all cores. What the missing warming steps have to do with either clock, no run separates. The first `ptap` may begin early or run without holes; none of these orders did both.

### Old start and rest, new order between product 1.0 and 1.32

> The old order up to the first product, the new order from there to product 1.32 (h1, where product 1.32 came 66 to 67 us behind product 1.0 against 70.8 in the kernel before), with inv:0.1.0 behind product 1.1, and the old order from product 1.32 on. If the 4 us that h1 has over the kernel before at product 1.32 last to the end: 0.992 to 0.996 of before, the fastest kernel of the study. If the old order of the rest leans on what the old order has done by then (as the new rest leaned on the new start in h2): product 1.32 to 2.0 takes 62 to 64 us instead of 60.3 and the time is 0.998 to 1.003.

501.86 against 501.45, 1.0001 [0.9966, 1.0036]; 1.0 to 1.32 takes 68.6 (before 69.8), so most of the 4 us that h1 had there did not come back. No version that ran beats the kernel before.

## Why the prediction was wrong, point by point

**The start, -4.5, measured +0.8.** The step "so I let this gap go, -3.2" held in its letter (3.23 to 0.99) and failed in its sum: the logits of half 0.1 start 6.8 later (76.7 for 69.9), so the gap closed because the work ahead of it grew. From the first `logr` to the end of VectorE's last `low` core 5 takes 89.73 - 23.12 = 66.6, against 84.82 - 23.87 = 60.9 in core 2 of the kernel before: +5.7, where (4) and (5) had +3.4 - 1.1 = +2.3. Of the 5.7, 61.88 - 57.47 = 4.4 is VectorE's busy time, and 1.3 is idle time between its steps. The term that was mis-sized is (5), "one collision less": with (4) at its +3.4, +1.0 is left for it. New long collisions of `sub`, 2.27 - 0.67 = 1.6 at 33.0 and 4.40 - 2 x 1.45 = 1.5 at 58.7, outweigh old ones that went, as of two pairs of casts (3.55 and 3.40 for 2 x 1.41 = 2.8). Behind that stretch a third of `sub` costs 2.59 - 1.16 = 1.4 at 94.6 (1.16 is 0.8 of 1.45, as in the prediction), where the kernel before has 1.87 - 1.45 = 0.4. `setup:0.0`, (1), gave 0.75 on these two cores (23.87 to 23.12), and 0.25 in the medians of the cores, of 1.2. Why the logits come 6.8 later wasn't settled (e8).

**Products 1.0 to 1.31, "nothing", measured +3.1.** This step failed outright. The chain through the parts' DMA was named rightly as what sets this stage, but "the same steps stand in the same order in the change" was not true: `sum:0.1.2`, `inv:0.1.1` and `mul:0.1.3` had gone behind products, the last one onto VectorE into a row of three GpSimd steps. That hold makes nearly all of the loss: where it did not happen, on one core of e1, the stage takes 67.4, and 71.2 to 73.8 on the other seven; where the steps stand ahead of the products again, in e5, 67.6. Term (3) of the start counted the first of the three as a gain of 2.0 and did not ask who waits for it; e5 shows 0.4 gained there and 5.3 lost here by the three together.

**1.32 to P, -1.7, measured +1.0 (and -1.1 in e1).** The mechanism was right: `mul` and `sub` fell as forecast, and on core 5 the excess over free rows is 4 x (3.61 - 2.42) + 3 x (1.95 - 1.45) + (1.72 - 1.45) = 6.5 us, for 3.9. One step, `low:3.0.6`, makes 4.4 of it. "0.3 each" was right for all but that one, which no spread over 13 steps could hold. Freed of it, the stage takes 263.9, and 263.3 was forecast.

**The tail, +5.2, measured +5.2.** Each size came out: `rim` end P + 18.8, first `ptap` P + 21.2, last end P + 62.5. The reason was half of it: the 21 taps and the order of `sq1:4`, `gb1r:4` and `norm1:4` each hold the first `ptap` by nearly the same time, and b2 shows that taking the taps away frees nothing.

**The rivals.** C's time, 511.6, is what was measured, but by luck: it had a start that gains 4.5 and 13 collisions of 1.08 in the middle, and the runs show a start that gains nothing and two holds of 5.8 and 6.8, one of them ahead of the middle. D is not seen: VectorE's idle time in the middle hardly grew on core 5, 268.00 - 258.08 = 9.9 for 8.8, and fell to 7.7 in the median of the cores.

## What to carry to other kernels

Where a VectorE step that reads two SBUF operands meets GpSimd, look at the whole row of GpSimd steps that are ready there, not at the one that runs: in e1, with a step in third place that had to wait for VectorE, VectorE went first. Before a step is counted as gained because it moved behind other work, follow who waits for it on the in-order engines of the next chain. And compare stages by their median over all cores, since the slowest core is another one in each run.

## What was not expected of the hardware

How long VectorE is held depends on the queue behind GpSimd's next step. In the ten kernels in which `low:3.0.3` stood ready as third, `low:3.0.6` took 6.76 to 6.84 on 79 of 80 cores (2.57 on one); in the six in which it didn't, 2.55 to 2.64 on 46 of 48 and 3.7 on two, and there the `ptap` that was ready waited for VectorE. `mul:0.1.3` in its row took 5.69 to 5.79 on 47 of 48 cores, and 1.21 on the other. Two or more GpSimd steps that are ready one behind the other thus passed ahead of a VectorE step that had begun to wait, on all but these two cores. The Trainium skill ("SBUF — State Buffer", section "Who interferes with whom") says that whoever issues first has the shared port pair for a whole instruction and the other blocks; for each single instruction the trace agrees (2.18 from the end of GpSimd's `low` at 277.65 to the end of VectorE's). Over the row it does not: GpSimd's steps of 273.34 and 274.44 ran ahead of VectorE's, which had begun at 273.00. What decides who is next when one instruction hands over to another, these runs show only by its outcome; why it goes that way stays open.
